# Perceiver layer on 8 cores: joints without GpSimd's drain, and another wait ahead of the last stage's loads

## The edit

The blocks of the four stages are made without GpSimd's drain at their end, and the barrier behind them is by semaphores alone. `F_AFTER` falls from 288 used code tiles to 8, so each load of stage `f` waits only for what its own slot held: load j for 8 x (17 + j) used tiles.

```diff
-F_AFTER = 36 * CODE_TILES
+F_AFTER = CODE_TILES
...
     def end(self):
         self.nc.clear_and_free_semaphores(self.sems)
-        self.nc.all_engine_barrier()
+        self.nc.all_engine_barrier(sem_only=True)
...
-        block = ctx.enter_context(nc.Block())
+        block = ctx.enter_context(nc.Block(no_gpsimd_drain=True))
```

## What the kernel has to compute

```python
def reference(x, pos_BxS, ctx_1024, ...):
    x = x + _L0_xattn_ref(_layernorm(x), ...)   # attention, then gated MLP, on 512 features
    x = x + _L0_attn_ref(_layernorm(x), ...)    # 32 query heads, 8 key heads of 128
    x = x + _L0_ffn_ref(_layernorm(x), ...)     # 2048 x 2048 product and 16 low-rank experts, top 2
    return x

def _dequant_matmul(x, qw, scales):             # the four projections of _L0_attn_ref
    w = (qw.astype(jnp.float32) - ZERO) * jnp.repeat(scales, GS, axis=0)
    return x @ w
```

## Where the time went without the edit

| | |
|---|---|
| median of 3 runs | 582.41 us |
| the profiled execution's own time | 581.74 us |
| its span, slowest core (0) | 579.9 us |
| spans of the 8 cores | 572.2 to 579.9 us |
| busy, share of the span: PE, DVE, ACT, POOL | 69%, 60%, 47%, 19% |
| mean granted TensorE clock, core 0 | 0.851 |
| GpSimd's DMA queue (q0) | 5760 packets, 20.97 MB, 43.1% of 16 engines |
| SyncE's and ScalarE's queue (q1) | 11394 packets, 36.55 MB, 19.2% of 16 engines |

### Its profile

How to read it: one execution, slowest core, us unless ns; L and a number is a source line. 1 busy time by engine, 2 the same in 40 slices (tenths; PEclk the granted TensorE clock), 3 DMA queues, 4 the chain that set the end, 5 groups by cost and what they waited for, 6 DMA issues and landing times. The chain is left out here.

```text
span 579.9 us, 9876 instructions; the slowest of 8 cores (572.2 to 579.9 us)
## 1 busy us (share of the span) xinstructions
PE 398.5 (69%) x3942; PEld 345.6 (60%) x3942; DVE 345.5 (60%) x520; ACT 271.4 (47%) x818; POOL 110.1 (19%) x129
## 2 busy tenths in 40 slices
PE   3678968767950000005799787988898889975996
PEld 3657858656740000005698687978787887864764
DVE  3787284697580000006968688756576667667696
ACT  0464425656610000001666675387747776745562
POOL 0450016676530000001111211000000000003353
PEclk9958898787985555556889998799989999998999
DMA  7999505199999999992399999940010000499200
GB/s 216 342 320 334 197 1 151 11 80 83 86 84 87 88 86 85 88 90 59 37 77 84 86 86 86 88 48 1 3 35 13 3 1 2 148 310 337 115 1 36
DMA packets 20433, 59.23 MB, mean 102 GB/s; under 512 B 5522, under 2 KB 6034, under 8 KB 20132
## 3 DMA queue, kind: packets, MB, share of 16 engines
q0 software_dynamic: 5760, 20.97, 43.1%
q1 hardware_dynamic: 11394, 36.55, 19.2%
q10 hardware_dynamic: 3234, 1.09, 1.0%
HBM read 120.99 MB, written 0.52 MB: 210 GB/s over the span
## 5 line engine op out<-in xcount | busy, mean ns | idle before, releaser
L1643 PE MATMUL g_bank<-g_low_XH,ring 128*128 128x128 f16 x768 | 97.6, 226 | 20.5 <-DVE g_bank L1425 10.3
L1551 ACT ACTIVATE g_bank<-g_bank,tables_ST 128x128 f32<-128x128 f32 x284 | 78.2, 362 | 50.9 <-PE g_bank L1644 50.3
L1644 PE MATMUL g_bank<-g_low_XL,ring 128*128 128x128 f16 x768 | 97.2, 226 | 0.0
L1425 DVE TENSOR_TENSOR g_bank<-g_bank,tables_ST 128x512 f32<-128x512 f32 x119 | 78.4, 694 | 26.8 <-PE g_bank L1644 25.7
L1643 PEld LDWEIGHTS g_bank<-g_low_XH,ring 128*128 128x128 fp8e4 x768 | 77.0, 101 | 26.6 <-DVE g_bank L1425 13.3
L304 POOL TENSOR_TENSOR WL<-ring,WH 128x512 fp32r<-128x512 f32 x49 | 66.9, 1377 | 65.9 <-ACT WH L295 65.6
L1644 PEld LDWEIGHTS g_bank<-g_low_XL,ring 128*128 128x128 fp8e4 x768 | 78.0, 102 | 1.2 <-issue 1.0
L295 ACT ACTIVATE WH<-ring 128x512 fp32r<-128x512 f32 x105 | 62.5, 629 | 29.4 <-PE f_bank L326 10.8
L380 PE MATMUL g_bank<-identity 128*128 128x128 f32 x24 | 4.8, 386 | 98.9 <-PEq L178 98.9
L1643 PE MATMUL g_bank<-g_CH,ring 128*128 128x128 f16 x512 | 63.1, 221 | 10.4 <-ACT g_bank L1551 9.1
L304 DVE TENSOR_TENSOR WL<-ring,WH 128x512 fp32r<-128x512 f32 x56 | 58.4, 1078 | 19.7 <-ACT WH L295 19.5
(11 more groups left out here) (336 smaller groups left out, 799.7 us busy)
## 6 DMA issues: line engine op xcount, KB each, us to landing
ring<-in_g_stream POOLq DMA_DIRECT2D x40, 512.0 KB, 28.1
ring<-in_m_stream SPq DMA_DIRECT2D x26, 512.0 KB, 19.4
ring<-in_f_stream SPq DMA_DIRECT2D x24, 512.0 KB, 17.1
ring<-in_a_stream SPq DMA_DIRECT2D x8, 512.0 KB, 14.6
residual<-in_x SPq DMA_DIRECT2D x4, 256.0 KB, 6.4
early<-in_a_read SPq DMA_DIRECT2D x1, 1024.0 KB, 11.3
early<-in_m_read SPq DMA_DIRECT2D x1, 1024.0 KB, 5.0
early<-in_g_scale_rows SPq DMA_DIRECT2D x1, 768.0 KB, 5.1
```

The source lines that it names most:

```text
L1425: dve.tensor_tensor(scaled_to(c, k), blocks4(chain_bank(c)[:, :]), ratio(c, k).unsqueeze(2).broadcast_to([P, 4, P]), ALU.mult).then_inc(sc ...
L1551: last = act.activation(dst[:, j, :], src[:, j, :], ACT.Copy, scale=ratio(c, k)[:, j:j + 1])
L1643: pe.matmul(bank[:, cols], codes[:, cols], high[:, k, :], start=k == 0 and j == 0, stop=False, skip_group_check=True)
L1644: mm = pe.matmul(bank[:, cols], codes[:, cols], low_part[:, k, :], start=False, stop=True, skip_group_check=True)
```

## Forecast, written ahead of the run

No engine was taken to bound the kernel where the change acts, but the joint between second and third stage, where GpSimd's drain waits for its queue: 582.4 - 91 - 3 = 488.4 us, predicted as 488 us, range 481 to 502 us.

## On the chip

The kernel now needs 16.1% less time.

| | before | after |
|---|---|---|
| median | 582.31 us (582.01 to 583.93, 4 runs) | 489.01 us (487.51 to 490.48, 4 runs) |
| ratio | | 0.8393, 95% interval 0.8362 to 0.8424 |
| spans of the 8 cores in the profiled execution | 572.2 to 579.9 us | 482.2 to 485.5 us |
| mean granted clock, by core | 0.851 to 0.863 | 0.914 to 0.925 |
| busy PE, slowest core | 398.5 us | 399.9 us |

The account below looks back on a forecast made before the run.

Parts of the forecast that it names:

- The 91 us of the joint: Between second and third stage: VectorE's 93.33 us idle shrinks to about the 2.25 us of the last joint, saving 91 us.
- the forecast's own sum: Second stage's end: 24 code loads, issued from 111.7 us, take about 145 us at 87 GB/s, ending near 262 us.
- That codes come in time: Third stage: code loads take 6.0 us, 8 us when sharing; slot 39 lands near 400 us, wanted near 420 us.
- That the earlier loads of the last stage bring little: Last stage's loads start near 277 us but bring little themselves, since that stage isn't waiting on them much.
- 3 us more from shorter barriers and a TensorE that doesn't restart at a low clock: Added gain of 3 us: shorter barriers at the other joints and TensorE not restarting at clock 0.50.
- The barriers: Other joints between stages: shorter barriers save time, counted within the 3 us shared with TensorE's clock.
- The clock: TensorE doesn't restart at clock 0.50, counted within the 3 us shared with shorter barriers.
- the large term: Joint between second and third stage: the wait for code loads goes, saving 91 us.
- The way in which the time would have ended on the other side: GpSimd still empties its queue before its next-stage work, early last-stage loads lengthen what follows: about 586 us; slower 0.02.
- 87 GB/s as the speed of that queue: GpSimd's code loads between second and third stage: DMA engines are full (share 1.02) at 87 GB/s.

## Review

### Why the prediction was right, and which of its terms were not

**The main cause.** Before, each stage's block ended in a drain of GpSimd, a wait until the engine's own outstanding work is done, and the drain at the end of the second stage waited until the 24 code loads in GpSimd's own queue had landed. By 161.8 us GpSimd had issued them all, the last landed at 263.9 us, and the third stage began 1.96 us later, as it did on every core. VectorE idled for 90.3 to 93.3 us by core, and the other engines stood as well. With the change VectorE idles 1.3 us there, and the time goes from 582.31 to 489.01 us. With the drains removed from the blocks alone the idle was 1.4 us; with only the barriers made semaphore-only it stayed above 94 us and the kernel took 585.08 us against 585.11. With 12 loads in the queue in place of 24 it was 21 us, and the stage began 1.46 us after the twelfth landed, again on every core. And with all drains kept, but a load that reads a quarter of the bytes, it was 0.96 us and the kernel took 489.75 us.

**The 91 us of the joint: right.** The forecast took the idle of 93.33 us and left the 2.25 us that the joint before the last stage showed. It was 92.0 us (93.33 - 1.33) on the slowest core before, 90.9 us in the mean over the cores. That the queue empties near 262 us doesn't follow from the forecast's own sum (111.7 + 145 is 257); the first load took 10.7 us to land and each further one 6.15 us, which gives the 263.9 us measured.

**That codes come in time: right.** The forecast reckoned 6.0 us for a code load, 8 us where it shares the engines with loads of the last stage, and no wait. Measured were 6.15 us alone and 8.3 us shared. It had the last code load land near 400 us and wanted near 420 us; it landed at 384.5 us and its slot was used from about 418 us. Stage `g` took 259.0 us before and 259.1 us after, in the mean over the cores, and nothing in it waited for a code load.

**That the earlier loads of the last stage bring little: right.** Alone they gave a ratio of 0.9998 (0.9978 to 1.0018).

**3 us more from shorter barriers and a TensorE that doesn't restart at a low clock: the step that failed.** It was two terms, and the runs bear out neither.

- The barriers: the barrier's form is worth 0.05 us (1.38 against 1.33 us at the joint behind the second stage). The joint before the last stage did go from 2.25 to 0.99 us, but by something else. The earlier loads alone, with the old joints, bring it to 1.0 us on every core, and the new joints alone leave it at 1.5 to 3.3 us. Before, SyncE was still issuing its burst of 24 loads until 524.2 us (498.15 + 26.04), when VectorE had ended at 523.1 us. On the five cores where VectorE idled over 1 us there, the last stage began 1.1 us after SyncE's last issue. The joint between the first two stages kept its 6.7 us of idle TensorE.
- The clock: TensorE still restarts at 0.50, its lower level of 1.2 GHz. At this joint it now idles 6.5 us in place of 98.9, and its first 24 matmuls of the third stage take no less time. On core 0, before and then after:

```profile
265.81 4.76 PE L380 MATMUL g_bank<-identity 128*128 128x128 f32 x24 [98.85 <-PEq L178]
...
167.37 5.46 PE L380 MATMUL g_bank<-identity 128*128 128x128 f32 x24 [6.51 <-PEq L178]
```

  By core they took 4.6 to 5.5 us before and 4.8 to 5.5 us after. The first 9 us of the stage on core 0 had a granted clock of 0.80 before and 0.71 after, the first 130 us 0.91 to 0.96 before and 0.90 to 0.94 after, by core, so nothing was won.
- On two other chips something was lost that the forecast had no term for. Once the wait was gone, some cores went through those 130 us at a mean of 0.76 to 0.80, between TensorE's two levels of 1.2 and 2.4 GHz. The third stage then takes 265 to 268 us in place of 257 to 264, and the kernel about 497 us in place of 489. In three profiles with a wait of 90 us or more at the joint (the kernel before, the earlier loads alone, the barriers alone), all 24 cores had 0.89 to 0.96 there. In six without it, 14 of 48 cores had 0.76 to 0.80: those were in the full change and the joints alone on the two other chips and in the kernel with the drains removed alone; the profile of the result and that of the load that reads a quarter of the bytes had none.

So 488 us was close to 489.01 because the large term was right within 1 us; that the sum came as near as it did is in part luck. The 3 us were added for effects that aren't there, and in their place the slowest core gained 2 us more than the mean, as the spans of the cores lie closer together (3.3 us in place of 7.7). On another chip the full change took 497.19 us, against 586.8 us before, which is within the range of 481 to 502 us that was given, but the forecast had no term for it.

**The way in which the time would have ended on the other side** (the wait moves to GpSimd's first work in the next stage): it doesn't. GpSimd's first instruction of the third stage starts at 168.9 us, while 15 of its loads are still on their way: the ninth landed at 167.0 us and the tenth at 173.1 us.

**What the forecast didn't see:** why 24 loads take 150 us. It took 87 GB/s as the speed of that queue. The rate counts bytes written (24 loads of 512 KB are the 12.6 MB that pass in 145 us at 87 GB/s); the codes lie in HBM as int32 and are cast to bytes on the way, so four times as much is read, 340 to 348 GB/s at 85 to 87 written. With a load that reads only a quarter, a packet held an engine for 0.20 us in place of 0.69 us. The Trainium skill, "DMA: Bandwidth & Descriptors", section "SWDGE vs HWDGE vs iDMA", says that a cast during the transfer is done only by DMAs that GpSimd issues. No run here tried the cast on another queue.

### What to carry to other kernels

When all engines stand still at a stage's end while the DMA engines are full, look at which queue is full: a drain waits for the transfers its engine has issued, needed or not, and here the semaphores of the slots were enough. Read a queue's rate on both sides (bytes written and HBM bytes read) before calling it slow. And don't count a low clock in a wait as a loss to be won back: the restart at 0.50 stood behind a pause of 6.5 us as behind one of 98.9 us.

### What the runs showed of the hardware

- GpSimd's drain waits for its DMAs to land, 93 us here for 24 loads. The next stage began 1.88 to 1.96 us after the 24th landing on all 24 profiled cores of three kernels with the drain, and 1.46 us after the twelfth on all 8 cores of the kernel with 12 loads. Without that drain the joint passed in 1.3 to 1.4 us, with either form of the barrier; with the drain and nothing left to land, in 0.96 us.
- A casting load from int32 to bytes holds an engine for 0.69 us a packet where a plain one of the same 4096 bytes written holds it for 0.20 us.
- Without the wait ahead of it, the same stage with the same instructions was granted 0.90 to 0.95 or 0.76 to 0.80 in its first 130 us, core by core and run by run. With the wait cut to 21 us, two cores took 268 and 270 us for stage `g` and the other six 263 to 265 us. Why a core falls into one or the other isn't shown by these runs, nor that the long wait is what spares it: all 24 profiled cores with the long wait had the higher clock, but so had all 8 of the kernel whose loads read a quarter of the bytes, which has no wait. In the second profile of the kernel with the joint changes alone, on cores 0 and 2, the last 30 us of that stretch read:

```profile
270.00:300.00 30.00, 26.88 (x348) 24.92 (x346) 21.20 (x37) 19.03 (x76) 0.53 (x1) 0.94 1.01 85
...
270.00:300.00 30.00, 28.93 (x330) 27.04 (x328) 19.67 (x34) 15.59 (x62) 0.53 (x1) 0.81 1.02 85
```

  The Trainium skill, "TensorE: Matmul & The Clock Gate", Part 1 on the HAM clock gate, section "Seeing it yourself", tells of a peak-current limiter that takes a whole die to 13/16 of the clock when three of its cores run dense matmuls. A granted clock of 0.81 on core 2 is near that figure.
- SyncE issued each of the 24 loads of the last stage in 0.33 us where they were spread over 145 us, but 24 in a burst took it 26 us, 0.3 to 2.9 us for each, and the joint behind the burst waited for it.
